# Rebuilt opening of a fused attention and expert kernel on 8 cores: keys projected and split in halves, GpSimd's clears moved

## What was changed

The weights of queries and keys are transposed ahead of the biases, and warming matmuls are regrouped. The biases are folded by VectorE ahead of the normalisation. The transposed tokens come in halves: two tiles by ScalarE, the other two by VectorE. The keys are projected in two halves into two PSUM banks, and each half is copied and split on its own. The key stack is made ahead of the first position queries. The second set of early position queries, the low parts of the other 384 queries and a small fold of the identity move from ahead of the loop into its first tiles. GpSimd now makes the selection table, and its clears stand behind the content queries: one behind those of tiles 8 to 15, five behind those of the last 16 tiles. Some waits move with this.

```diff
@@ -79,7 +79,7 @@
 PIECES = 6
-WARM = (3, 5, 1, 1, 2, 5)
+WARM = (3, 3, 3, 1, 5)
 NA13 = 4
@@ -226,9 +226,9 @@
-        Q_B, QS_B, QA_B, K_B, KS_B, REST_B = S[2], S[0], [S[0], S[2]], T[1], [T[0], S[1], O, Y], S[3]
-        ROWS_B, REL_B, WARM_B = [O, O, Y, Y], S[1], [T[0]] * 4 + [S[2]] * 2
-        XT_B = [S[3], Y]
+        Q_B, QS_B, QA_B, K_B, KS_B, REST_B = S[2], S[0], [S[0], T[0]], [T[1], S[3]], [T[0], S[1], O, S[2]], Y
+        ROWS_B, REL_B, WARM_B = [O, O, Y, Y], S[1], [T[0]] * 5
+        XT_B = [S[3], O, Y, Y]
         A13, C, CW, YE = [S[1], S[2], S[0], O], [T[0], S[3]], [S[3], Y], [T[1], O]
...
@@ -330,7 +333,7 @@
-        N_MASK = 18
+        N_MASK, N_PAD = 17, 12
         N_TABLES = 9
@@ -409,7 +412,7 @@
             sp.dma_start(out_bias_row, bo.rearrange("(a n) -> a n", a=1)).then_inc(s_late, 16)
-            sp.wait_ge(s_mask, N_MASK)
+            sp.wait_ge(s_row0, 1)
             sp.dma_start(shared_bias_row, sb2.rearrange("(a n) -> a n", a=1)).then_inc(s_late, 16)
@@ -476,14 +479,18 @@
             pool.wait_ge(s_xn1, NT)
-            mask(pool.memset(v_pad[:, :, :], 0.0))
-            mask(pool.memset(rows[:, 0, :], 0.0))
-            mask(pool.memset(cwT_hl[CW_HI:, :], 0.0))
-            mask(pool.memset(cwT[:, :], 0.0))
-            mask(pool.memset(cwT[0:1, :], 1.0))
-            mask(pool.memset(gt[:, :, :, :], 0.0))
-            mask(pool.memset(sel[:, :, :], ABSENT))
-            assert count[0] == N_MASK, count[0]
+            pool.wait_ge(s_small, 1)
+            for k in range(2):
+                at = slice(2 * k * ROWS, (2 * k + 1) * ROWS)
+                for h in range(HG):
+                    shape = [ROWS, QT, DK]
+                    last = pool.tensor_tensor(out=to_all[at, h, :, k, :],
+                                              in0=eye8[at, :].unsqueeze(1).to_broadcast(shape),
+                                              in1=groupmask[at, h:h + 1].unsqueeze(2).to_broadcast(shape), op=ALU.mult)
+            last.then_inc(s_tab, 1)
+            pool.wait_ge(s_tab, 1)
+            pool.memset(rows[:, 0, :], 0.0).then_inc(s_row0, 1)
+            pool.wait_ge(s_row0, 1)
@@ -507,7 +514,7 @@
-                pool.wait_ge(s_kf, 1)
+                pool.wait_ge(s_kf, HALVES)
                 hi, lo = k_split[:, LEFT, 0, :], k_split[:, LEFT, 1, :]
@@ -543,6 +550,9 @@
             content_queries(tiles_of(0))
+            pool.wait_ge(s_qc, 2)
+            mask(pool.memset(v_pad[:, :, :], 0.0))
+            assert count[0] == N_PAD, count[0]
             pool.wait_ge(s_qr2, 1)
@@ -557,6 +567,13 @@
             content_queries(tiles_of(3))
+            pool.wait_ge(s_qc, 5)
+            mask(pool.memset(cwT_hl[CW_HI:, :], 0.0))
+            mask(pool.memset(cwT[:, :], 0.0))
+            mask(pool.memset(cwT[0:1, :], 1.0))
+            mask(pool.memset(gt[:, :, :, :], 0.0))
+            mask(pool.memset(sel[:, :, :], ABSENT))
+            assert count[0] == N_MASK, count[0]
             for g in range(2, NT):
@@ -654,21 +671,20 @@
                 last = V.tensor_copy(to_rows[at, 1, k * DK:(k + 1) * DK], eye8[at, :])
-            step(last)
-            dve.wait_ge(s_rstd[0], 1)
-            for t in range(NT):
-                V.tensor_scalar(xn[:, t, :], x_in[:, t, :], stats[0][:, 0, t:t + 1], stats[0][:, 3, t:t + 1],
-                                ALU.subtract, ALU.mult).then_inc(s_xn1, 1)
-
-
-            dve.wait_ge(s_wTp, 1)
+            last.then_inc(s_small, 1)
+            dve.wait_ge(s_bTp, 1)
             step(V.tensor_copy(cols[:, :], QS_B[:, 0:NA]))
...
             last.then_inc(s_cols, 1)
+            dve.wait_ge(s_rstd[0], 1)
+            for t in range(NT):
+                V.tensor_scalar(xn[:, t, :], x_in[:, t, :], stats[0][:, 0, t:t + 1], stats[0][:, 3, t:t + 1],
+                                ALU.subtract, ALU.mult).then_inc(s_xn1, 1)
+            low_line(1, LEFT)
             dve.wait_ge(s_tp1b, 1)
-            V.tensor_copy(xnT[:, P:], XT_B[1][:, 0:SEQ - P]).then_inc(s_xT1b, 1)
+            V.tensor_copy(xnT[:, HN:], XT_B[2][:, 0:HN]).then_inc(s_xT1b, 1)
@@ -677,16 +693,10 @@
             low_queries(0, slice(0, P), Q_B[:, 0:P])
-            low_line(1, LEFT)
-            for k in range(2):
-                at = slice(2 * k * ROWS, (2 * k + 1) * ROWS)
-                shape = [ROWS, HG, QT, DK]
-                last = V.tensor_tensor(to_all[at, :, :, k, :], eye8[at, :].unsqueeze(1).unsqueeze(1).to_broadcast(shape),
-                                       groupmask[at, :].unsqueeze(2).unsqueeze(3).to_broadcast(shape), ALU.mult)
-            last.then_inc(s_tab, 1)
-            dve.wait_ge(s_kh, 1)
-            V.scalar_tensor_tensor(k_split[:, RIGHT, 1, :], K_B[:, :], key_bias[:, RIGHT:RIGHT + 1],
-                                   k_split[:, RIGHT, 0, :], ALU.add, ALU.subtract).then_inc(s_kl, 1)
+            for n in range(HALVES):
+                dve.wait_ge(s_kh, n + 1)
+                V.scalar_tensor_tensor(k_split[:, RIGHT, 1, half(n)], K_B[n][:, half(n)], key_bias[:, RIGHT:RIGHT + 1],
+                                       k_split[:, RIGHT, 0, half(n)], ALU.add, ALU.subtract).then_inc(s_kl, 1)
             dve.wait_ge(s_qst, 1)
@@ -702,13 +712,9 @@
-            early_position(0)
             dve.wait_ge(s_ksp, 1)
             V.tensor_copy(k_stack[:, 3, RIGHT, :], KS_B[3][0:STACK, :]).then_inc(s_ksv, 1)
-            early_position(1)
-            low_queries(1, slice(P, SEQ), REST_B[:, 0:SEQ - P])
-            V.tensor_reduce(eye32[:, :], ident[:, :].rearrange("p (g e) -> p e g", e=EXPERTS), AX,
-                            ALU.add).then_inc(s_eye, 1)
+            early_position(0)
@@ -837,7 +843,14 @@
                     row_max(t)
+                    if t == 0:
+                        low_queries(1, slice(P, SEQ), REST_B[:, 0:SEQ - P])
                     row_max(t + 1)
+                if t == 0:
+                    early_position(1)
+                if t == 6:
+                    V.tensor_reduce(eye32[:, :], ident[:, :].rearrange("p (g e) -> p e g", e=EXPERTS), AX,
+                                    ALU.add).then_inc(s_eye, 1)
                 for at, part in parts:
@@ -926,11 +939,12 @@
             high_line(1, LEFT)
-            act.wait_ge(s_wTp, 2)
+            act.wait_ge(s_wTp, 1)
             for n, (dst, scale) in enumerate(((wqT, SCALE), (wkT, 1.0))):
                 A.activation(dst, Q_B[:, n * P:(n + 1) * P], ACT.Copy, scale=scale).then_inc(s_wst, 1)
-            act.wait_ge(s_tp1, 1)
-            A.activation(xnT[:, 0:P], XT_B[0][:, 0:P], ACT.Copy).then_inc(s_xT1, 1)
+            for t in range(HT):
+                act.wait_ge(s_tp1, t + 1)
+                A.activation(xnT[:, t * P:(t + 1) * P], XT_B[t][:, 0:P], ACT.Copy).then_inc(s_xT1, 1)
             act.wait_ge(s_cols, 1)
@@ -947,18 +961,20 @@
             high_queries(0, slice(0, P), Q_B[:, 0:P])
-            act.wait_ge(s_k, 1)
-            A.activation(k_split[:, RIGHT, 0, :], K_B[:, :], ACT.Identity,
-                         bias=key_bias[:, RIGHT:RIGHT + 1]).then_inc(s_kh, 1)
+            for n in range(HALVES):
+                act.wait_ge(s_k, n + 1)
+                A.activation(k_split[:, RIGHT, 0, half(n)], K_B[n][:, half(n)], ACT.Identity,
+                             bias=key_bias[:, RIGHT:RIGHT + 1]).then_inc(s_kh, 1)
             act.wait_ge(s_qsp, 1)
...
                          ACT.Copy).then_inc(s_qst, 1)
-            high_queries(1, slice(P, SEQ), REST_B[:, 0:SEQ - P])
             act.wait_ge(s_ksp, 1)
...
                 A.activation(k_stack[:, c, RIGHT, :], KS_B[c][0:STACK, :], ACT.Copy).then_inc(s_ks, 1)
-            act.wait_ge(s_kl, 1)
-            A.activation(keys_full, K_B[:, :], ACT.Copy).then_inc(s_kf, 1)
+            high_queries(1, slice(P, SEQ), REST_B[:, 0:SEQ - P])
+            act.wait_ge(s_kl, 2)
+            for n in range(HALVES):
+                A.activation(keys_full[:, half(n)], K_B[n][:, half(n)], ACT.Copy).then_inc(s_kf, 1)
             extend_line(1, LEFT)
@@ -1028,7 +1044,7 @@
                     act.wait_ge(s_vp, 1)
-                    act.wait_ge(s_mask, N_MASK)
+                    act.wait_ge(s_mask, N_PAD)
                     A.activation(v_pad[:, :, :].rearrange("p n (a b) -> p n a b", a=HG)[:, :, :, 0:DK],
@@ -1082,25 +1098,26 @@
             warm(1)
-            pe.wait_ge(s_bias, 64)
-            pe.transpose(QS_B[:, 0:NA], bias_rows, ident[0:NA, 0:NA]).then_inc(s_wTp, 1)
             pe.wait_ge(s_wqk, 32)
...
             warm(2)
+            pe.wait_ge(s_bias, 64)
+            pe.transpose(QS_B[:, 0:NA], bias_rows, ident[0:NA, 0:NA]).then_inc(s_bTp, 1)
+            warm(3)
             for t in range(NT):
                 pe.wait_ge(s_xn1, t + 1)
-                bank, at = (XT_B[0], 0) if t == 0 else (XT_B[1], t - 1)
-                last = pe.transpose(bank[:, at * P:(at + 1) * P], xn[:, t, :], ident[:, :])
-                if t == 0:
+                at = max(t - HT, 0) * P
```

(37 more changed lines are left out.)

## The computation

```python
def _L0_attn_ref(x, Wq, bq, Wk, bk, Wv, bv, Wo, bo, rel_table):   # 16 heads of 8
    Q, K, V = (heads(einsum('bne,fe->bnf', x, W) + b) for W, b in ...)
    rel_pos = clip(pos[:, None] - pos[None, :] + 127, 0, 254)
    scores = (einsum('bhid,bhjd->bhij', Q, K) + einsum('bhid,ijd->bhij', Q, rel_table[rel_pos])) / sqrt(8)
    return einsum('bne,fe->bnf', merge(softmax(scores) @ V), Wo) + bo

x = x + _layernorm(_L0_attn_ref(_layernorm(x), ...))
# then a gate that takes 4 of 32 experts (in 4 of 8 groups), experts
# silu(x w1 + b1) * (x w3 + b3) @ w2 + b2 of 64 columns, and one shared expert
x = x + _layernorm(_L0_ffn_ref(_layernorm(x), ...))
```

## Where the time went without the edit

| | |
|---|---|
| time, median of 3 runs | 158.71 us (158.58 to 159.32) |
| profiled execution: time, span of its slowest core | 158.88 us, 157.2 us |
| spans of the 8 cores | 155.8 to 157.2 us |
| TensorE busy | 146.1 us, 93% |
| VectorE busy | 116.5 us, 74% |
| ScalarE busy | 96.8 us, 62% |
| GpSimd busy | 62.4 us, 40% |
| granted TensorE clock | 0.991 to 1.0 |

### Its profile

How to read it: one execution, slowest core, us unless ns; L and a number is a source line. 1 busy time by engine, 2 the same in 40 slices (tenths; PEclk the granted TensorE clock), 3 DMA queues, 4 the chain that set the end, 5 groups by cost and what they waited for, 6 DMA issues and landing times.

```text
span 157.2 us, 4532 instructions; the slowest of 8 cores (155.8 to 157.2 us)
## 1 busy us (share of the span) xinstructions
PE 146.1 (93%) x1764; PEld 113.1 (72%) x1764; DVE 116.5 (74%) x311; ACT 96.8 (62%) x242; POOL 62.4 (40%) x84
## 2 busy tenths in 40 slices
PE   5999899999999999999996999899999989999970
PEld 4866465675667787777664776686998869999970
DVE  2778897968547795677699769716998797688663
ACT  3348799869656877467797788725349544333410
POOL 6289395999992749700658200010110000010001
PEclk9999999999999999999999999999999999999999
DMA  3010223014795000057000000000000000001001
GB/s 93 10 30 28 71 65 90 11 67 117 167 225 170 0 4 4 0 138 152 0 4 0 4 0 2 4 4 0 0 4 0 2 0 6 0 0 38 0 0 33
DMA packets 7039, 6.07 MB, mean 39 GB/s; under 512 B 739, under 2 KB 6378, under 8 KB 7018
## 3 DMA queue, kind: packets, MB, share of 16 engines
q1 hardware_dynamic: 6640, 5.64, 14.0%
q10 hardware_dynamic: 378, 0.14, 0.3%
HBM read 5.01 MB, written 0.77 MB: 37 GB/s over the span
## 4 chain that ended last, share of the span: by engine, by line
PE 63%; issue 12%; DVE 10%; ACT 8%; POOL 4%; POOLq 1%; DVEq 0%; ACTq 0%
PE T L1057 11%; PE O L1218 9%; ACT probs L968 7%; PE S L1191 7%; PE S L1182 6%; PE T L1293 5%; DVE neg_max L715 3%; PE S L1263 3%; PE S L1265 3%; PE S L1264 3%; POOL qp L503 2%; PE Y L1066 2%; PE T L1073 2%; PE Y L1063 1%; PE Y L1150 1%
## 5 line engine op out<-in xcount | busy, mean ns | idle before, releaser
L715 DVE TENSOR_REDUCE neg_max<-S 128x1 f32<-128x512 f32 x64 | 41.1, 685 | 15.7 <-PE S L1191 15.4
L968 ACT ACTIVATE probs<-S,neg_max 128x512 f32<-128x512 f32 x64 | 43.4, 690 | 3.7 <-DVE neg_max L715 3.7
L1057 PE MATMUL T<-ident,probs 128*128 128x128 f32 x256 | 33.7, 273 | 1.0 <-ACT probsT L976 0.5
L976 ACT ACTIVATE probsT<-T 128x512 f32<-128x512 f32 x35 | 20.9, 602 | 16.2 <-PE T L1057 16.1
L1057 PEld LDWEIGHTS T<-ident,probs 128*128 128x128 f32 x256 | 28.7, 141 | 2.2 <-ACT probs L968 1.3
L474 POOL TENSOR_TENSOR stats<-stats,mhalf 128x2 f32<-128x2 f32 (+1 forms) x7 | 5.2, 746 | 52.9 <-DVE stats L604 52.9
L1015 ACT ACTIVATE act<-S,late_cols 128x256 f32<-128x256 f32 x30 | 14.2, 474 | 18.5 <-PE S L1265 18.5
L1182 PE MATMUL S<-k_stack,qc 96*32 96x512 f16 (+12 forms) x320 | 20.0, 338 | 0.8 <-ACT k_stack L959 0.4
L722 DVE COPY probsT<-T 128x512 f32<-128x512 f32 x29 | 19.8, 682 | 1.1 <-PE T L1057 0.9
L1218 PE MATMUL O<-probsT,v_pad 128*32 128x128 f32 x512 | 19.8, 278 | 0.2 <-ACT v_pad L1032 0.2
L1191 PE MATMUL S<-toep,qp 128*128 128x264 f16 (+23 forms) x128 | 18.5, 267 | 0.0
(11 more groups left out here) (198 smaller groups left out, 219.0 us busy)
## 6 DMA issues: line engine op xcount, KB each, us to landing
toep<-embedding_lines_dram SPq DMA_DIRECT2D x2, 192.0 KB
k_stack<-splits_dram SPq DMA_DIRECT2D x3, 128.0 KB, 2.7
q_stack<-splits_dram SPq DMA_DIRECT2D x3, 96.0 KB, 2.2
x_in<-in_L_attn_x SPq DMA_DIRECT2D x1, 256.0 KB, 3.3
splits_dram<-h_sb SPq DMA_DIRECT2D x1, 256.0 KB, 2.1
out_dram<-xn SPq DMA_DIRECT2D x2, 128.0 KB, 1.8
splits_dram<-act SPq DMA_DIRECT2D x1, 192.0 KB, 2.5
w<-in_L_ffn_sw SPq DMA_DIRECT2D x2, 64.0 KB, 2.7
```

Source lines behind the costliest of these rows:

```text
L715: V.tensor_reduce(neg_max[:, t:t + 1], S[t % NS][:, :], AX, ALU.max, negate=True).then_inc(s_m, 1)
L968: A.activation(probs[:, t % NE, :], S[t % NS][:, :], ACT.Exp, bias=neg_max[:, t:t + 1], accum_out=sums[:, t:t + 1]).then_inc(s_e, 1)
L976: A.activation(probsT[:, g % 2, :, at:at + QT], T[t % NTB][:, :].rearrange("p (n i) -> p n i", i=QT), ACT.Copy).then_inc(s_ta, 1)
L1057: last = pe.transpose(bank[:, t * P:(t + 1) * P], src[:, t, :], ident[:, :])
```

## Measured

Run time went up by 2.1%.

The kernel after takes 162.26 us (median of 4 runs, 161.25 to 163.63) against 158.68 us before (158.58 to 159.32). The ratio is 1.0211, with a 95% interval of 1.0176 to 1.0247: 2.1% slower. The spans of the cores were 155.8 to 157.2 us; they are now 156.6 to 160.4 us, so the cores have also drifted apart.

What follows compares the result with a forecast made beforehand. The prediction took the opening's VectorE, GpSimd and reload chain, then almost gapless TensorE, as the bound. Earlier scores and later low queries netted plus 0.2 us: 158.7 + 0.2 = 158.9 us, range 157.7 to 160.0.

Steps and rivals of the forecast that it cites:

- The later normalisation: Opening, VectorE: normalised tokens wait behind the bias transpose and three bias operations, with two more warming matmuls; estimated cost 0.3 us.
- its way to slower: Opening: a late bias transpose holds normalisation over 1 us and the delayed reload delays late weights; 160.0 us, slower 0.25.
- The halved keys: Opening key chain: copies and splits overlap, saving 0.9 us; after 0.3 us given back, first scores about 0.7 us sooner.
- The low queries: First tiles: behind the first row maximum they end 2.0 us after first scores begin, 0.4 us later than before.
- 0.2 us of room: Query-stack reload: lands at 21.4 us, GpSimd starts on it at 21.62 us, so 0.2 us of slack.
- GpSimd would pass the delay on: Up to tile 16: GpSimd is in the chain, so the later reload adds 0.2 to 0.3 us.
- The store and reload: Query stack's round trip through memory: the last issue at about 19.2 us lands 2.2 us later, at 21.4 us.
- A wait would cost its own length: Tile loop: TensorE is almost gapless, so a shift reaches the kernel's end undiminished; here plus 0.2 to 0.3 us.
- GpSimd's clears would fit: Tile loop, GpSimd: its memsets fit in its idle time behind the query-stack work; no cost added.

## Review

### Why the prediction was wrong

The prediction was 158.9 us, no change, with a range up to 160.0 us, and the kernel takes 162.26 us, 2.1% more. The main cause is the order of work on two engines in the opening, measured part by part in the kernel before. With the biases transposed behind three warming matmuls and folded ahead of the normalisation it was 1.0% slower (about 1.6 us); with the low queries behind the first row maximum 0.5% (0.75 us); with both 1.7% (about 2.7 us). The change has both. It also has keys that are ready 0.8 us sooner and, on five of eight cores, a store made up to 1.9 us longer by an instruction fetch; what these two make of the time isn't measured one by one.

- *The later normalisation was priced at 0.3 us.* This step failed most. Normalisation started 1.3 us later (median 8.0 instead of 6.7 us). On the slowest core the bias transpose stands in TensorE's order behind three warming matmuls at the lower clock level (six passes in 1.49 us), and VectorE sat idle for 1.51 us for it; on the eight cores this wait was 0.47 to 1.58 us. The prediction counted the extra instructions alone. It did name a bias transpose that holds normalisation by over 1 us, but as its way to slower and not in its sum, and this is what came. TensorE came to the transpose straight from the warming matmuls, without a wait for the biases to load.
- *The halved keys were to bring the first scores 0.7 us sooner.* The gain is there, and the sum was wrong through the step above. Against the kernel before with both moves, the first row maximum came 0.8 us sooner in the kernel after (medians 16.3 and 15.5 us), with the halved keys and the rest of its opening together. But in the kernel before the bias order alone took 1.4 us, so that it came 0.3 us later than before, and not 0.7 us sooner.
- *The low queries were to end 0.4 us later.* They stood where the prediction put them, right behind the first row maximum, but began 1.7 us later (medians 14.4 and 16.1 us), since the 0.7 us of earlier scores weren't there. The reload had 0.2 us of room on the core that the prediction read, but none on four others of the kernel before, where GpSimd already waited 0.06 to 0.26 us for it. That GpSimd would pass the delay on was right: in the kernel before with this move alone GpSimd waited 0.4 to 1.0 us for it on every core, and the time rose by 0.75 us, a part of which may be a fall of TensorE's clock that one of its cores shows at 17.0 us.
- *The store and reload were taken to keep their length.* On three cores they did. On five the store took 3.57 to 4.24 us instead of about 2.4, as a 16 KB fetch of TensorE's instructions held the DMA engine that carried a sixteenth of it. With 36 instructions added to TensorE's stream, at no added length, the store was short again on every core (2.34 to 2.42 us), at the same late issue; but the kernel then took 162.06 us, so what the long store costs is not shown by this. This collision was in no step of the prediction. The Trainium skill, "DMA: Bandwidth & Descriptors", section "Queues, rings and completion order", says that a DMA engine takes turns between its queues by whole packets; by that rule a 16 KB packet that has started holds the next ones back, and the trace agrees: on the slowest core the last 16 of the store's 256 packets began at 19.66 us, where the fetch ended, and the other 240 had begun by 19.0 us.
- *A wait would cost its own length.* On the two cores where TensorE waited 2.10 and 2.25 us for GpSimd, its clock went to 1.2 GHz for 3.4 us, and their later part took about 0.9 us longer than that of the others. These were the slowest cores of that execution. In three of the four executions one or two cores have the mean granted clock of these two, 0.982 or 0.983, and the fourth was the shortest, 161.25 us. The length of a wait does not settle it: with the clear of the value pad moved, two cores waited 2.56 and 2.58 us at this place and kept their clock.
- *GpSimd's clears would fit.* They did where the change has them: the later part is 131.0 us as before. The 2.2 us clear beside the store was innocent; with the clear moved away from it, behind the left keys, the store stayed long on four cores, and the kernel took 164.5 us, as TensorE then waited for GpSimd's next content queries.

With the low queries alone put back ahead of the first row maximum, the kernel after took 160.56 us, 1.7 us less: this undoes both their delay and most of the collision. With one more warming matmul, or with the old order of VectorE, it took 160.0 us, which is not clear of noise from the former. The last 0.6 to 0.9% isn't split up. Two things are seen in it: a store of 2.7 to 3.2 us on most cores, with an 8 KB fetch among its packets, and a first row maximum no earlier than before in spite of the halved keys.

What stays open is the clock at the start. Six profiled kernels fold the biases ahead of the normalisation with no further warming matmul, and there TensorE sat idle ahead of the token transposes; on five of their 48 cores it was still at 1.2 GHz until 12.8 us or later. On the 32 cores of the other four kernels, some of which had such an idle gap too, none was later than 11.6 us. But two of the six had no such core in 16, so that the gap is a suspicion only.

### What to carry to other kernels

When an instruction is moved ahead on one engine, look for what its operand stands behind on the engine that makes it: here a fold of 0.4 us brought with it a wait of 1.5 us for a transpose that was queued behind warming matmuls. Where a small result starts a round trip through memory, it goes ahead of the loop even if the loop's first step then waits; here there was idle time for it. When cores of the same program drift apart, compare one DMA's length on each core, and see whether an instruction fetch lies in it.

### What the hardware showed

- An instruction fetch of 16 KB took 0.9 to 1.6 us around the store, and on the slowest core of the kernel after the last 16 of the store's 256 packets, one engine's share, began when the fetch ended. The store took 2.33 to 2.42 us wherever the 16 KB fetch was over ahead of its packets, 2.35 to 2.94 us with a 16 KB fetch that began 0 to 0.6 us behind its issue, 2.7 to 3.2 us with an 8 KB fetch that began 1.1 to 1.5 us behind it, and 3.6 to 4.5 us with a 16 KB fetch that began 1.0 to 2.3 us behind it.
- Where the fetch falls differs from core to core of one execution of the kernel after. On five cores it began 0.04 to 0.14 us after TensorE had gone on from its wait ahead of the fifth tile's scores, and this was 1.3 us behind the issue of the store; on three it began 1.1 to 1.2 us ahead of that issue.
- The same key projection of 256 columns took 0.60 us on a core whose clock had been raised to 2.4 GHz at 7.8 us and 1.06 us on one whose clock was raised at 13.3 us:

```profile
9.68 0.60 PE L1118 MATMUL T<-xnT,probsT 128*128 128x256 f32 x2
```

```profile
10.15 1.06 PE L1118 MATMUL T<-xnT,probsT 128*128 128x256 f32 x2
```
